# ScalarE's rows three ahead, the attention's end 16 parts ahead and its moments on ScalarE, in the stage that writes the relation tables

### What is the reference?

```python
# end of layer 0, on what the attention gathered
skip = feat @ Ws + bs
g = sigmoid(concatenate([skip, agg, skip - agg], -1) @ Wg + bg)
rst = g * skip + (1.0 - g) * agg
rst = (rst - mu) * rsqrt(var + 1e-05) * gamma + beta      # mu, var over the 128 features
rst = where(rst >= 0, rst, alpha * rst)
x = x + rst
# start of layer 1: a table of 8 rows for every node
h = maximum(layernorm(x), 0.0)
xw = einsum('ni,rio->rno', h, weight)     # 8 relations
own = h @ self_weight
```

### What does the change do?

ScalarE normalizes rows three windows ahead and copies the transposes two ahead, in rings of four instead of two; TensorE transposes two windows ahead. Sixteen parts of the attention's end run before the loop instead of nine. ScalarE instead of VectorE applies the moments (seven activations a chunk) and evicts the own rows. Loads are issued in another order, and the load of x and of the late records are split. In other blocks some semaphores are shared instead of their own, with higher counts and no other order.

```diff
-        h, ht = sb("h", [P, 2, F]), sb("ht", [P, 2, F])
+        h, ht = sb("h", [P, 4, F]), sb("ht", [P, 4, F])
+        MID = 50
+        FRONT = 2 * C7 + 2
...
         def attention_end(e):
...
                 chained(e.tensor_tensor(tmp[:, :, :], tmp[:, :, :], wide(z[:, b, :], F), ALU.mult))
+                follow(e)
+                chained(e.tensor_tensor(agg[:, :, :], agg[:, :, :], tmp[:, :, :], ALU.add))
                 yield
                 follow(e)
-                chained(e.tensor_tensor(agg[:, :, :], agg[:, :, :], tmp[:, :, :], ALU.add))
-                follow(e)
-                turns["end", c] = k.norms
-                normalize(k, e, agg[:, :, :], stats_a[:, :, :], moments_a[:, :, :], C7, k.norms)
-                e.wait_ge(k.s_norm, k.norms + 1)
+                turns["end", c] = number = k.norms
                 k.norms += 1
+                measure(k, e, agg[:, :, :], stats_a[:, :, :], moments_a[:, :, :], C7)
                 yield
-                chained(e.tensor_tensor(tmp[:, :, :], agg[:, :, :], wide(moments_a[:, :, 1], F), ALU.mult))
-                follow(e)
-                chained(e.tensor_tensor(tmp[:, :, :], tmp[:, :, :], wide(moments_a[:, :, 0], F), ALU.add))
+                settle(k, e, moments_a[:, :, :], C7, number)
                 yield
-                follow(e)
+                if c == 0:
+                    e.wait_ge(s_small, 16 * 4)
+                e.wait_ge(s_applied, c + 1)
                 chained(e.tensor_tensor(tmp[:, :, :], tmp[:, :, :], over(gamma[:, :], C7), ALU.mult))
...
+                if c == 2:
+                    e.wait_ge(s_rows, 16)
                 chained(e.tensor_tensor(x, x, tmp[:, :, :], ALU.add))
...
         def vector(e):
-            e.wait_ge(s_par, 16 * 6)
+            e.wait_ge(s_par, 32)
             end = attention_end(e)
-            for _ in range(C7 + 2):
+            for _ in range(FRONT):
                 next(end)
...
-                if (w + 2) % C7 == 0 and w + 2 < W:
-                    norm_rows((w + 2) // C7)
+                if (w + 4) % C7 == 0 and w + 4 < W:
+                    norm_rows((w + 4) // C7)
...
                 e.tensor_copy(xw[:, s, 0:4 * F], k.psum[2 + b]).then_inc(s_lo, 1)
-                e.tensor_copy(k.acc[:, w, :], k.psum[6 + b][:, 0:F]).then_inc(s_own, 1)
                 next(end, None)
...
         def scalar(e):
...
                     if i == 3:
                         deviation(k, e, moments_a[:, :, 1], turns["end", c])
+                    if i == 4:
+                        e.wait_ge(k.s_norm, turns["end", c] + 1)
+                        for j in range(C7):
+                            one = e.activation(tmp[:, j, :], agg[:, j, :], ACT.Identity, bias=moments_a[:, j, 0:1], scale=moments_a[:, j, 1:2])
+                        one.then_inc(s_applied, 1)
...
-            ended(C7 + 2)
+            ended(FRONT)
             rows_of(0)
+            rows_of(1)
+            rows_of(2)
             turned(0)
-            rows_of(1)
+            turned(1)
             for w in range(W):
                 b, s = w % 2, w % 4
+                if w + 3 < W:
+                    rows_of(w + 3)
                 if w + 2 < W:
-                    rows_of(w + 2)
-                if w + 1 < W:
-                    turned(w + 1)
+                    turned(w + 2)
...
                 e.copy(xw[:, s, 4 * F:8 * F], k.psum[4 + b]).then_inc(s_hi, 1)
+                e.copy(k.acc[:, w, :], k.psum[6 + b][:, 0:F]).then_inc(s_own, 1)
                 ended(1)

         def tensor(e):
...
             turn(0)
+            turn(1)
             for w in range(W):
-                b = w % 2
-                if w + 1 < W:
-                    turn(w + 1)
+                b, mine = w % 2, ht[:, w % 4, :]
+                if w + 2 < W:
+                    turn(w + 2)
...
         def sync(e):
-            e.dma_start(moved[:, :, :], k.raw_src[:, ET - LATER:ET, :]).then_inc(s_moved, 16)
-            e.dma_start(k.x[:, 0:W, :], a["x"].rearrange("(w p) f -> p w f", p=P)).then_inc(s_par, 16)
-            ...  # then Wg, bg, alpha, gamma, beta (s_par), weight, self_weight (s_rest), skip 0, 1, 2
+            e.dma_start(moved[:, 0:C7, :], k.raw_src[:, ET - LATER:ET - LATER + C7, :]).then_inc(s_moved[0], 16)
+            ...  # then Wg, bg (s_par), skip 0
+            e.dma_start(moved[:, C7:MID, :], k.raw_src[:, ET - LATER + C7:ET - LATER + MID, :]).then_inc(s_moved[1], 16)
+            ...  # then alpha, gamma, beta (s_small), skip 1
+            e.dma_start(k.x[:, 0:2 * C7, :], x_rows[:, 0:2 * C7, :]).then_inc(s_small, 16)
+            ...  # then weight, self_weight (s_rest), skip 2
+            e.dma_start(moved[:, MID:LATER, :], k.raw_src[:, ET - LATER + MID:ET, :]).then_inc(s_moved[2], 16)
+            e.dma_start(k.x[:, 2 * C7:W, :], x_rows[:, 2 * C7:W, :]).then_inc(s_rows, 16)
+            ...  # then skip 3
```

More of the change, by code:

```diff
@@ L136, in build_program @@
         k.s_one = k.sem("s_one")
+        k.s_tr, k.s_ht, k.s_mm = k.sem("s_tr"), k.sem("s_ht"), k.sem("s_mm")
+        k.s_rows_in, k.s_rows_out = ([k.sem(f"s_rows_{n}{i}") for i in range(2)] for n in ("in", "out"))
         k.ones_made = 0
@@ L303, in sort_edges @@
         s_x = [k.sem(f"s_x{i}") for i in range(2)]
-        s_ht, s_tr, s_mm, s_qv, s_kept = (k.sem(f"s_{n}") for n in ("ht", "tr", "mm", "qv", "kept"))
+        s_qv, s_kept = k.sem("s_qv"), k.sem("s_kept")
         s_kstore = [k.sem(f"s_kstore{i}") for i in range(4)]
@@ L493, in vector @@
                 s = w % 4
-                e.wait_ge(s_mm, w + 1)
+                e.wait_ge(k.s_mm, w + 1)
                 if w >= 4:
@@ L545, in tensor @@
                 if w >= 2:
-                    e.wait_ge(s_ht, w - 1)
-                e.transpose(k.psum[b][:, 0:P], h[:, b, :], k.ident[:, :]).then_inc(s_tr, 1)
+                    e.wait_ge(k.s_ht, w - 1)
+                e.transpose(k.psum[b][:, 0:P], h[:, b, :], k.ident[:, :]).then_inc(k.s_tr, 1)
                 bank = k.psum[2 + s]
@@ L553, in tensor @@
                     e.wait_ge(s_kept, w - 3)
-                e.wait_ge(s_ht, w + 1)
+                e.wait_ge(k.s_ht, w + 1)
                 e.matmul(bank[:, :], ht[:, b, :], w4[:, :, :].rearrange("p a f -> p (a f)"), start=True, stop=False)
-                e.matmul(bank[:, :], k.ones[0:1, :], b4[:, :, :].rearrange("p a f -> p (a f)"), start=False, stop=True).then_inc(s_mm, 1)
+                e.matmul(bank[:, :], k.ones[0:1, :], b4[:, :, :].rearrange("p a f -> p (a f)"), start=False, stop=True).then_inc(k.s_mm, 1)
                 for j, four in enumerate(fours(w)):
@@ L592, in scalar @@
                 if w >= 2:
-                    e.wait_ge(s_tr, w - 1)
+                    e.wait_ge(k.s_tr, w - 1)
                 e.activation(h[:, b, :], xin[:, c % 2, i, :], ACT.Relu, bias=moments[:, c % 2, i, 0:1],
@@ L596, in scalar @@
                 if w >= 2:
-                    e.wait_ge(s_mm, w - 1)
-                e.wait_ge(s_tr, w + 1)
-                e.copy(ht[:, b, :], k.psum[b][:, 0:P]).then_inc(s_ht, 1)
+                    e.wait_ge(k.s_mm, w - 1)
+                e.wait_ge(k.s_tr, w + 1)
+                e.copy(ht[:, b, :], k.psum[b][:, 0:P]).then_inc(k.s_ht, 1)
                 bank = k.psum[2 + s]
@@ L1085, in attention_to_relation @@
         moved = sb("moved", [P, LATER, CS])
-        s_moved, s_placed = k.sem("s_r_moved"), k.sem("s_r_placed")
+        s_moved, s_placed = [k.sem(f"s_r_moved{i}") for i in range(3)], k.sem("s_r_placed")
+        s_small = k.sem("s_r_small")
+        MID = 50
         flat_src = k.rec["src"].rearrange("p t c -> (p t) c")
-        s_par, s_rest, s_z, s_gate, s_used = (k.sem(f"s_r_{n}") for n in ("par", "rest", "z", "gate", "used"))
+        s_par, s_rest, s_z, s_gate, s_used, s_applied, s_rows = (k.sem(f"s_r_{n}") for n in ("par", "rest", "z", "gate", "used", "applied", "rows"))
         s_skip = [k.sem(f"s_r_skip{i}") for i in range(2)]
-        s_tr, s_ht, s_mm, s_lo, s_hi, s_own = (k.sem(f"s_r_{n}") for n in ("tr", "ht", "mm", "lo", "hi", "own"))
+        s_lo, s_hi, s_own = (k.sem(f"s_r_{n}") for n in ("lo", "hi", "own"))
         every = lambda name, n: row_of(a[name]).to_broadcast([P, n])
         sums = k.sums[:, :, 0:HD].rearrange("p w (h d) -> p w h d", h=H)
+        x_rows = a["x"].rearrange("(w p) f -> p w f", p=P)
         xw_rows = k.table_xw.rearrange("(w p r) f -> w p (r f)", p=P, r=R)
@@ L1200, in vector @@
                 b, s = w % 2, w % 4
-                if (w + 2) % C7 == 0 and w + 2 < W:
-                    norm_rows((w + 2) // C7)
-                e.wait_ge(s_mm, w + 1)
+                if (w + 4) % C7 == 0 and w + 4 < W:
+                    norm_rows((w + 4) // C7)
+                e.wait_ge(k.s_mm, W + w + 1)
                 if w >= 4:
@@ L1217, in rows_of @@
             def rows_of(w):
-                (c, i), b = divmod(w, C7), w % 2
+                c, i = divmod(w, C7)
                 if i == 0:
@@ L1221, in rows_of @@
```

(92 more changed lines are left out.)

4 lines of the change are left out of this document (2 added, 2 removed).

### What did one profiled run look like?

The page is one execution under the profiler, slowest core; times in us unless marked ns, Lnnn a source line. Parts: engine busy times, 40 slices in busy tenths (PEclk is TensorE's granted clock), DMA queues, the critical chain, the costliest instruction groups (busy, mean ns, idle before and its releaser), DMA issues. The chain is left out here.

```text
span 15518.0 us, 209727 instructions
## 1 busy us (share of the span) xinstructions
PE 8862.3 (57%) x56575; PEld 6820.2 (44%) x56575; DVE 9808.6 (63%) x34143; ACT 2733.4 (18%) x7107; POOL 11205.7 (72%) x11475
## 2 busy tenths in 40 slices
PE   7766547777777775655555455554344444444444
PEld 2222216666666664344444444444333333333333
DVE  8977657877887787866666677776433333333333
ACT  0011114444444443311111111111000001100000
POOL 3777777777777776677777777776677774477775
PEclk9966669999999998855555555555555555555555
DMA  2011122222222223322222322223222224222224
GB/s 82 11 43 52 50 58 69 69 69 69 69 69 69 69 68 86 136 65 58 58 58 57 56 62 62 62 61 56 69 60 59 60 60 84 75 60 59 60 60 79
DMA packets 682779, 1001.12 MB, mean 65 GB/s; under 512 B 233065, under 2 KB 474850, under 8 KB 681506
## 3 DMA queue, kind: packets, MB, share of 16 engines
q0 software_dynamic: 392896, 680.65, 18.9%
q1 hardware_dynamic: 288738, 307.05, 6.4%
HBM read 801.59 MB, written 185.28 MB: 64 GB/s over the span
## 5 line engine op out<-in xcount | busy, mean ns | idle before, releaser
L1672 DVE TENSOR_TENSOR acc<-banks,acc 128x128 f32 x3328 | 970.0, 291 | 2774.0 <-PE banks L1630 2411.6
L748 POOL DMA_INDIRECT far_sum_dst<-table_h,recs_sum_dst x1664 | 1596.1, 959 | 695.0 <-issue 506.5
L635 POOL DMA_INDIRECT rec_dst<-stage_dst_sort,row_dst_sort x1563 | 1565.4, 1002 | 695.2 <-issue 475.6
L748 POOL DMA_INDIRECT far_sum_src<-table_h,recs_sum_src x1664 | 1625.7, 977 | 598.2 <-issue 506.5
L748 POOL DMA_INDIRECT far_att<-table_qv,recs_att x1664 | 1631.2, 980 | 528.7 <-issue 506.2
L748 POOL DMA_INDIRECT far_rel_dst<-table_xw,recs_rel_dst x1664 | 1580.0, 950 | 558.7 <-issue 506.5
L748 POOL DMA_INDIRECT far_rel_src<-table_xw,recs_rel_src x1664 | 1582.7, 951 | 536.9 <-issue 506.8
L1485 DVE TENSOR_TENSOR acc<-banks,acc 128x128 f32 x3328 | 970.0, 291 | 1228.7 <-PE banks L1411 1114.3
L1630 PE MATMUL banks<-far_sum_src,hot_sum_src 128*128 128x128 f32 x3328 | 847.2, 436 | 1305.9 <-DVE hot_sum_src L1663 840.0
L1630 PE MATMUL banks<-far_sum_dst,hot_sum_dst 128*128 128x128 f32 x3328 | 848.0, 436 | 1217.7 <-DVE hot_sum_dst L1663 928.5
L849 POOL DMA_INDIRECT rec_src<-moved_att,row_src x1248 | 1250.8, 1002 | 380.4 <-issue 380.4
(11 more groups left out here) (317 smaller groups left out, 21414.5 us busy)
## 6 DMA issues: line engine op xcount, KB each, us to landing
table_xw<-xw_rel_tables SPq DMA_DIRECT2D x98, 512.0 KB, 2.7
far_att<-table_qv,recs_att POOLq DMA_INDIRECT x1664
far_rel_dst<-table_xw,recs_rel_dst POOLq DMA_INDIRECT x1664
far_rel_src<-table_xw,recs_rel_src POOLq DMA_INDIRECT x1664
far_sum_src<-table_h,recs_sum_src POOLq DMA_INDIRECT x1664
far_sum_dst<-table_h,recs_sum_dst POOLq DMA_INDIRECT x1664
rec_dst<-stage_dst_sort,row_dst_sort POOLq DMA_INDIRECT x1563
rec_src<-moved_att,row_src POOLq DMA_INDIRECT x1248
```

What stands on the lines that cost most here:

```text
L635: e.indirect_dma_start(out=flat_dst, out_offset=bass.IndirectOffsetOnAxis(ap=row["dst"][:, c + i:c + i + 1], axis=0), in_=stage["dst"][:, ...
L748: e.indirect_dma_start(out=self.far[:, g % RING, t, :], out_offset=None, in_=table, in_offset=bass.IndirectOffsetOnAxis(ap=index, axis=0)) ...
L1672: e.tensor_tensor(acc[:, bass.ds(at[t], 1), :], sums[g0 % 4][:, t:t + 1, :], acc[:, bass.ds(at[t], 1), :], ALU.add).then_inc(k.s_sum, 1)
```

### How fast was the old version?

| | us |
|---|---|
| median of 3 runs | 15529.13 (15523.64 to 15542.78) |
| the profiled execution, its own time | 15519.78 |
| its span | 15518.0 |
| VectorE busy | 9808.6 (63%) |
| GpSimd busy | 11205.7 (72%) |
| TensorE busy | 8862.3 (57%) |
| ScalarE busy | 2733.4 (18%) |

### What happened to the run time?

About level: a run takes 0.31% less time than it did.

The changed kernel took 15478.65 us (median of 7 runs, 15467.89 to 15485.45) against 15523.64 us (7 runs, 15518.52 to 15542.78) for the kernel before: a ratio of 0.9969, 95% interval 0.9957 to 0.9980, 45 us less. The profiled executions span 15518.0 and 15470.3 us, 47.7 us apart.

The account below looks back on a forecast made before the run. VectorE's table loop bounds the stage: 420 - 27.5 - 28 - 17 - 20 + 32 = about 360 us; then GpSimd limits, closing near 6556 instead of 6610. Allowing slack, 47 us less: 15482 us, range 15466 to 15512.

Parts of the forecast that it names:

- The time, 15482 us (15466 to 15512): Whole kernel: forecast 47 us less; chances 0.80 faster by over 0.2%, 0.16 within 0.2%, 0.04 slower.
- 7 us of slack: Relation-table stage: closing near 6556 instead of 6610, the forecast allowed "a few us" and claimed 47 us less.
- GpSimd ends near 6552 us and becomes the limit: Scatters of the relation-table stage: starting some 7 us earlier, they end after the table loop, which ends near 6547.
- The stage closes within about 4 us of that: End of the relation-table stage: it closes near 6556 us instead of 6610, after GpSimd's end near 6552.
- The loop begins near 6187 and ends near 6547 us: Table loop: about 360 us instead of 420; initial wait cut from 32.1 to about 10 pays for seven more parts ahead.
- Twelve waits of 2.7 us for the moments on ScalarE, 32 us in all: Table loop: VectorE's next part waits for seven ScalarE activations, 3.4 us a stretch, after one copy of 0.69 us.
- The deeper rings take 20 of the 52.7 us that VectorE waits for the own-rows matmul: Table loop: deeper rings cut VectorE's wait for the own-rows matmul by perhaps 20 us.
- Work taken off VectorE shortens the loop: Table loop: the own-rows copy saves 27.5 us and the two moment passes some 28 us of VectorE's time there.
- Slower by ScalarE as a serial chain: Table loop: ScalarE holds back evictions, 4.8 us a window, 470 us, 15575 in all; slower by over 0.2%: chance 0.04.

### Why was the prediction right, and which of its steps missed?

The main cause of the outcome: before the change the stage that writes the relation tables was closed by its table loop (normalized rows, matmuls, evictions, stores), and GpSimd's scatters ended 47 us before it. The change shortened the path of the loop by 77 us (last eviction 500.5 us after the stage's first load before, 423.1 us after) and passed GpSimd's end on the way, so that GpSimd is the new limit. The stage got 53.0 us shorter: the 46.9 us from the start of the last scatter to that of the last eviction before, plus 12.2 us by which the last scatter itself came sooner (8.7 us of earlier start, 3.5 us of shorter scattering), less 6.1 us, as the next block's first gather comes 12.0 us after the last scatter's start where it came 5.9 us after the last eviction's. Two runs show it: with 60 of the 315 scatters left out, the changed kernel's stage fell from 453.4 to 428.8 us with an unmoved loop, while the kernel before gained nothing by the same cut (506.4 and 511.0 us). The whole kernel went from 15523.64 to 15478.65 us.

- *The time, 15482 us (15466 to 15512).* Measured 15478.65. The forecast gain of 47 us compares with 45 us measured, and with 47.7 us between the profiles. The mechanism held, but the close match is partly luck. The stage was forecast to close 54 us sooner (6556 for 6610) and became 53.0 us shorter; 7 us of slack were then taken off, with no row behind them, and 5.3 us were indeed lost outside the stage (it began 1.9 us later, and what follows took 3.4 us more). Over the eight profiled kernels these two parts differ by 14 and 33 us.
- *GpSimd ends near 6552 us and becomes the limit.* Held: its last scatter ended at 6549.4 us. The prediction counted only the earlier start, 7 us. From the stage's first load it was 8.7 us (10.9 to 2.2), and the scatters themselves took 3.5 us less (439.2 against 442.7 us), which the prediction put at nothing.
- *The stage closes within about 4 us of that.* This term was too small: 8.9 us pass between the end of the last scatter instruction and the next block's first load. When the table loop closed the stage, with 60 scatters fewer, 3.8 us passed from the last eviction's start to that load.
- *The loop begins near 6187 and ends near 6547 us.* It ran from 6180.8 to 6530.2 us, 349.4 us where 360 were forecast. The start was better because VectorE's first wait fell from 32.1 to 4.7 us, not to 10. The length was mis-sized in the waits: VectorE's busy time in the loop fell by 67.1 us (351.35 to 284.28), near the forecast 72.5, but its idle time, forecast to grow by 12 us, fell by 3.5 us (68.65 to 65.12). As GpSimd closed the stage, this miss of 10 us cost the forecast nothing.
- *Twelve waits of 2.7 us for the moments on ScalarE, 32 us in all.* The step failed in its place and in its size. Before the part that needs them VectorE takes the statistics of the next chunk's rows, so in the loop it waited there not at all (5.8 us in two waits ahead of the loop). But the square root for those statistics stands behind the seven activations on ScalarE, and in the loop VectorE waited 26.5 us for it, 3.6 before. That is 22.9 us more at another instruction, and a like wait of 3.6 us, for the square root of the attention's end, is gone. The lines of one chunk of the changed kernel's timeline show it (other lines between them are left out):

```profile
6352.92 1.45 DVE L700 BATCH_NORM_STATS2 stats_rel_tables<-x 128x6 f32<-128x128 f32 x7
6353.19 2.81 ACT L1258 ACTIVATE tmp_rel_tables<-agg_rel_tables,moments_a_rel_tables 128x128 f32<-128x128 f32 x7
...
6355.02 0.17 DVE L707 TENSOR_SCALAR moments_rel_tables<-moments_rel_tables 128x7 f32<-128x7 f32 x1
...
6357.06 0.23 ACT L729 ACTIVATE moments_rel_tables<-moments_rel_tables 128x7 f32<-128x7 f32 x1
6357.32 0.20 DVE L713 RECIPROCAL moments_rel_tables<-moments_rel_tables 128x7 f32<-128x7 f32 x1 [2.13 <-ACT moments_rel_tables L729]
```

- *The deeper rings take 20 of the 52.7 us that VectorE waits for the own-rows matmul.* The wait fell by 16.4 us, to 36.3, and 5.6 us of waits with no releaser in the profile went too. With rings of two, rows two ahead and nine parts ahead again, and nothing else undone, it was 82.7 us.
- *Work taken off VectorE shortens the loop.* This held, but the prediction counted that work for the loop alone. Each of the three parts of the change brings the loop's end forward. Its last eviction came 19.0 us later with the own-rows copy and the moment passes back on VectorE, 26.4 us later without the leads and the deeper rings, 27.2 us later with the old order of loads. But once GpSimd is the limit, the loop's end hardly counts: the stage grew by 3.6 us without the leads and rings, and by 8.5 us with the old loads, where GpSimd began 8.7 us later. No run undoes two parts, so which of them would have been enough alone is open. What VectorE's relief is worth in the changed kernel comes by another way, which the prediction did not see: with only the moment passes back on VectorE the 315 scatters take 455.0 instead of 439.2 us and the stage 469.1 instead of 453.4, while the loop's last eviction comes at 429.9, long before.
- *Slower by ScalarE as a serial chain.* Did not come: ScalarE was busy for 190.06 of the loop's 350 us, and a window took 3.6 us. The 4.8 us a window of this case stood on no row; and 50 us more than 15529 are 15579 us, not 15575.

The kernel as a whole does not resolve these parts. With the moments and the own-rows copy back on VectorE it took 15470.28 us although its stage was 14.6 us longer. The shares of the three parts come from one profile of each kernel, and two profiles of the kernel before differed in their stage by 4.6 us (one had 60 scatters fewer). The longer scatters were seen in two kernels, 453.7 us with the moment passes and the own-rows copy back on VectorE and 455.0 us with the moment passes alone.

### What carries over to other kernels?

Where several engines must all end before the next block, the gain is capped by the distance to the second-last end, plus what that end itself moves: here 77 us of shorter loop gave 53 us, 47 of distance and 6 from GpSimd's own earlier end less its longer tail. Write down every engine's end before summing what a change saves, and ask what the work moved does to the engine that ends next; work moved off VectorE can pay on GpSimd. An instruction that is moved to an in-order engine is waited for not only by its own reader, but by whatever stands behind it there.

### What did the runs show of the hardware?

A GpSimd scatter instruction took 0.96 us and was issued every 1.26 us while VectorE was idle (6531 to 6549 us of the changed kernel), and every 1.41 us on the mean before that (300 scatters in the 421.5 us from the first, at 6109.3, to 6530.8 us). Most of the difference comes where a scatter begins inside a VectorE pass with two input tensors in SBUF: the lengthened scatters lasted until 0.82 to 0.85 us after the pass's end, in all eight profiles. The lines of the changed kernel show both sides, a pass with two such inputs and a copy out of PSUM:

```profile
6361.69 1.07 DVE L1168 SCALAR_TENSOR_TENSOR tmp_rel_tables<-tmp_rel_tables 128x896 f32<-128x896 f32 x1
6361.78 1.82 POOL L1314 DMA_INDIRECT rec_src<-moved_rel_tables,row_src  x1 [0.30 <-issue]
...
6363.81 0.68 DVE L1218 COPY xw_rel_tables<-banks 128x512 f32<-128x512 f32 x1
6363.90 0.96 POOL L1314 DMA_INDIRECT rec_src<-moved_rel_tables,row_src  x1 [0.30 <-issue]
```

A pass with one input held them too: VectorE's multiplication by alpha (128x896 from SBUF to SBUF, 0.69 us where the two-input passes take 1.09). Eleven scatters began 0.10 us or more into it, in three of the kernels, and lasted until 0.82 or 0.83 us after its end (1.41 us for one that began 0.10 us in); those that began in its first 0.05 us took 0.96. Beside the statistics (one input in SBUF) they took 0.95 to 0.98 us.

The Trainium skill's page "GPSIMD Engine Reference", § 1 Specifications, says that GpSimd shares its SBUF interfaces with VectorE, with contention from VectorE instructions in a 2-port performance mode or with two SBUF inputs. The trace agrees on the two inputs: 1.82 us beside the two-input pass, 0.96 us beside the copy. Whether the one-input pass of 0.69 us ran in such a mode the trace does not record. That the shared interface is what the scatter waits for is the page's reading; the runs show only the timing.
